# Graph network row sums: one addition of the whole width per step instead of two halves

**Profiler page.** The page is one execution under the profiler, slowest core; times in us unless marked ns, Lnnn a source line. Parts: engine busy times, 40 slices in busy tenths (PEclk is TensorE's granted clock), DMA queues, the critical chain, the costliest instruction groups (busy, mean ns, idle before and its releaser), DMA issues. The chain is left out here.

```text
span 10602.0 us, 123289 instructions
## 1 busy us (share of the span) xinstructions
PE 5325.8 (50%) x34145; PEld 3998.9 (38%) x34377; DVE 5290.3 (50%) x12105; ACT 1187.6 (11%) x1986; POOL 6878.8 (65%) x6550
## 2 busy tenths in 40 slices
PE   3355551114666455545555479996255553777500
PEld 2244441113555333333333355553244443444300
DVE  4866666618444566666666623332266663222114
ACT  1011110101333000000000023331100000112100
POOL 0177772477771677767777647777477773677772
PEclk8566655555777677767777679998677775888755
DMA  2022221000000333323333310000133332222214
GB/s 108 15 50 48 50 50 44 12 17 1 1 1 4 105 89 90 89 82 91 90 91 90 72 35 1 1 1 1 42 100 101 100 100 25 64 42 45 41 17 128
DMA packets 389632, 565.06 MB, mean 53 GB/s; under 512 B 167023, under 2 KB 273742, under 8 KB 387790
## 3 DMA queue, kind: packets, MB, share of 16 engines
q0 software_dynamic: 250752, 361.10, 14.1%
q1 hardware_dynamic: 106802, 170.09, 5.2%
q10 hardware_dynamic: 31900, 32.09, 0.9%
HBM read 476.22 MB, written 90.87 MB: 53 GB/s over the span
## 5 line engine op out<-in xcount | busy, mean ns | idle before, releaser
L1435 PE MATMUL ps_sum<-msg,hot 128*128 128x256 f32 (+1 forms) x3456 | 1282.6, 550 | 1336.6 <-DVE acc L1409 629.2
L1435 PEld LDWEIGHTS ps_sum<-msg,hot 128*128 128x128 f32 x3456 | 978.0, 291 | 1640.9 <-DVE acc L1409 667.1
L1298 POOL DMA_INDIRECT by_dst<-rec_src,hyper_slot x896 | 982.3, 1096 | 571.4 <-issue 278.9
L1298 POOL DMA_INDIRECT by_gat<-g_fields,slot_gat x1024 | 1005.1, 982 | 484.2 <-issue 484.2
L1323 POOL DMA_INDIRECT rows<-node_h,from_src x848 | 969.8, 1144 | 505.2 <-issue 272.5
L2450 POOL DMA_INDIRECT rows<-gat_table,from_i x1024 | 1015.1, 991 | 350.9 <-issue 311.7
L1323 POOL DMA_INDIRECT rows<-hyper_out,to_hyper x880 | 997.2, 1133 | 321.5 <-issue 282.3
L787 POOL DMA_INDIRECT by_src<-rec,slot x831 | 889.5, 1070 | 479.5 <-issue 243.5
L1323 POOL DMA_INDIRECT rows<-node_h,to_dst x880 | 870.6, 989 | 397.4 <-issue 281.6
L1409 DVE TENSOR_TENSOR acc<-acc,ps_sum 128x128 f32 x3520 | 871.3, 287 | 460.6 <-PE ps_sum L1435 437.3
L1435 PE MATMUL ps_sum<-rows,hot 128*128 128x256 f32 x1760 | 634.6, 538 | 558.4 <-DMA rows<-node_h,to_dst 542.8
(11 more groups left out here) (526 smaller groups left out, 11263.8 us busy)
## 6 DMA issues: line engine op xcount, KB each, us to landing
row_src<-rows_src SPq DMA_DIRECT2D x104, 256.0 KB
row_dst<-rows_dst SPq DMA_DIRECT2D x104, 256.0 KB
expert_y<-y_rows ACTq DMA_DIRECT2D x28, 896.0 KB, 4.1
y<-expert_y SPq DMA_DIRECT2D x28, 896.0 KB, 12.9
by_gat<-g_fields,slot_gat POOLq DMA_INDIRECT x1024
rows<-gat_table,from_i POOLq DMA_INDIRECT x1024
by_dst<-rec_src,hyper_slot POOLq DMA_INDIRECT x896
rows<-hyper_out,to_hyper POOLq DMA_INDIRECT x880, 2.7
```

Source lines behind the costliest of these rows:

```text
L1298: pool.indirect_dma_start(out=self.out, out_offset=bass.IndirectOffsetOnAxis(ap=self.slot[:, at:at + 1], axis=0), in_=self.fields[:, at, : ...
L1435: pe.matmul(ps[u][:, 0:width], hot[h][:, u, :], msg[h][:, u, 0:width], start=True, stop=True).then_inc(summed, 1)
```

**Timings so far.**

- Time, median of 3 runs: 10598.7 us (10592.91 to 10601.69)
- Profiled execution: time, span: 10603.98 us, 10602.0 us
- Busy: POOL, PE, DVE: 6878.8 us, 5325.8 us, 5290.3 us
- Hyperedge sum (3493 to 4736 us): POOL, DVE, PE busy: 958.62 us, 786.60 us, 629.45 us of 1243 us
- Node sum (4776 to 6060 us): POOL, DVE, PE busy: 984.83 us, 800.24 us, 652.16 us of 1284 us
- Edge sum (7657 to 8816 us): POOL, DVE, PE busy: 861.34 us, 699.07 us, 634.60 us of 1159 us

**Reference program.**

```python
# layer 0: 106,250 edges, 8 heads of 32, 1,250 hyperedges
msg1  = Binv[edge][:, None, None] * alpha[:, :, None] * x_i
out_e = jax.ops.segment_sum(msg1, edge, num_segments=num_edges)
msg2  = Dinv[node][:, None, None] * alpha[:, :, None] * out_e[edge]
out_n = jax.ops.segment_sum(msg2, node, num_segments=num_nodes)
...
# layer 1
h    = x @ weight
msgs = edge_weight[:, None] * h[col]
out  = jax.ops.segment_sum(msgs, row, num_segments=x.shape[0])
```

**Modification.** Each step's PSUM tile is added in one operation over all its columns (256, or 257 in the hyperedge sum, which also counts edges). An addition now waits until the one just before it has ended. The counts that TensorE waits for before it writes a PSUM tile again are halved to match.

```diff
                     for u in range(HALF):
                         dve.wait_ge(summed, i * BODY + (h * HALF + u + 1))
-                        for c, (lo, hi) in enumerate(((0, F // 2), (F // 2, width))):
-                            n = (h * HALF + u) * 2 + c
-                            if not (is_first(i) and n < 2):
-                                dve.wait_ge(added, i * (2 * BODY) + (n - 1))
-                            into = total[:, bass.ds(tiles[u], 1), lo:hi].rearrange("p a w -> p (a w)")
-                            dve.tensor_tensor(into, into, ps[u][:, lo:hi], ALU.add).then_inc(added, 1)
+                        n = h * HALF + u
+                        if not (is_first(i) and n == 0):
+                            dve.wait_ge(added, i * BODY + n)
+                        into = total[:, bass.ds(tiles[u], 1), 0:width].rearrange("p a w -> p (a w)")
+                        dve.tensor_tensor(into, into, ps[u][:, 0:width], ALU.add).then_inc(added, 1)
...
-                                pe.wait_ge(added, i * (2 * BODY) + 2 * (h * HALF + u + 1 - HALF))
+                                pe.wait_ge(added, i * BODY + (h * HALF + u + 1 - HALF))
```

**Estimate beforehand.** GpSimd's gathers and their issue were taken to bound the three row sums. Later masks added 26 us in the first two sums and 4 us in the third, giving 10,629 us, range 10,572 to 10,715 us.

**Outcome.** The edit hardly moved the run time (+0.34%).

The kernel became slower by 0.34%: 10634.38 us (10631.15 to 10642.08) against 10601.38 us (10589.32 to 10607.80), medians of seven runs each, ratio 1.0034 with a 95% interval of 1.0023 to 1.0046. Predicted were 10,629 us.

A forecast was written before the change was run, and what follows sets the result against it.

The forecast's parts named there:

- the additions are off the path: In the three row sums VectorE waits for rows; shortening additions alone returns well under 1 us per stage.
- they act through the time at which masks start: Additions reach GpSimd through phase: a gather issue starting during mask building took 1.12 us instead of 0.95 us.
- The length of a wide addition: One 256-column addition was taken as 0.424 us, from an addition of that width that also reads PSUM.
- The gap between dependent additions: Between waiting VectorE additions 0.12 us was assumed, making eight take 4.23 us, 0.18 us more than before.
- a later mask lengthens the held-up issue by as much: In the first two sums, a later mask start lengthens the stretched gather issue by the same time.
- the forecast 0.12 us: Loss taken per half in the first two sums, some of 0.18 us hiding behind the loop turn; 26 us over 216 halves.
- such a jump on the earlier side: Moving a mask over 0.2 us earlier would make it catch the gather issue before instead.
- the prediction's straight line: Each delay of the mask adds equally to the stretched issue, over 216 halves of the first two sums.
- The third sum: Its additions mostly follow matmuls, so only 4 us were added for it.
- The prediction's other side: Gap only 0.07 us, masks about 0.15 us earlier, issues shrink by 32 us: 10,567 us; faster by over 0.2%: 0.20.

**Why the prediction was right, and which step was off.**

**The main cause.** GpSimd's gather issues bound the sums, at 0.95 us each and 0.30 us between them. An issue that starts while VectorE builds a one-hot mask (1.22 us) ends 0.82 us after the mask, if that is later than its usual 0.95 us; so a mask costs time by where in the cycle of 1.25 us it starts. A loop turn has two halves, each of eight steps with one mask and eight additions. Eight additions with waits between them take longer than sixteen that overlap (4.85 us against 4.05), so the change moved the masks, and the issues of the first two sums took 38.2 us more (18.2 and 20.0 us); the kernel became 33 us slower. With masks cut to one column in those sums, the two kernels took 10526.65 and 10527.24 us: no difference is left.

**That the additions are off the path: right.** VectorE did 199 us less work in all and the kernel was 33 us slower. Ahead of the message operations of the first two sums (the multiplication of gathered rows with their weights) VectorE waited 911.9 us for gathered rows before (445.7 + 466.2) and still 790.7 us after (389.4 + 401.3).

**That they act through the time at which masks start: right, and shown in both directions.** Delaying the masks of the kernel before by about 0.4 us, with its additions unchanged, cost 85 us. Delaying those of the changed kernel by one more wait, by up to 0.23 us, made it about 90 us faster (10634.38 to 10535.44 us, less 11 us by which the kernel before differed between the two timings), and 0.55% faster than the kernel before. An effect that changes sign with the delay can't be a longer chain of work.

**The length of a wide addition: right.** 0.424 us was taken from another addition of that width; 0.421 and 0.422 us were measured.

**The gap between dependent additions: the term that was mis-sized.** The prediction took 0.12 us from a mask and the operation that depends on it. It was 0.21 us between additions. Eight additions take 8 x 0.422 + 7 x 0.21 = 4.85 us, not 4.23. In the trace nearly every addition (2,448 of 2,608 in the three sums) is preceded by an instruction of VectorE's sequencer that by the program only waits (21 ns) and by a register operation (57 ns); between mask and dependent operation there stands a single one of 40 ns that waits. That this makes the difference was read off the trace and not tried by itself. The Trainium skill, "VectorE: DVE Perf Modes", section "The DRAIN you can't avoid", says of eight copies that a semaphore after each costs nothing extra. It does not say whether one copy waited for another; here additions that do wait for one another start 0.63 us apart with 0.42 us of work, so the wait is not free.

**That a later mask lengthens the held-up issue by as much: right in one half of two.** Masks came 0.80 us (3.97 to 4.77) and 0.64 us (4.30 to 4.94) later, not 0.18 and less. In a cycle of 0.95 + 0.30 = 1.25 us, one half's mask had started 0.34 us behind an issue and had 0.91 us to the next: moved by 0.80 us it stayed in the same gap, and the issue that it holds up went from 1.12 to 1.92 us. The other half's mask had started 0.67 us behind an issue, with 0.58 us to the next: moved by 0.64 us it passed the start of the next issue, and its cost fell from 0.52 us to nothing. The mean loss of a half in the hyperedge sum therefore rose from (0.17 + 0.52) / 2 to (0.97 + 0) / 2, by 0.14 us, near the forecast 0.12 us. The prediction knew such a jump on the earlier side alone (over 0.2 us earlier, where that mask stood 0.34 us behind the issue), and left it out on the later side.

So direction and mechanism were foreseen, and the size was luck. With the right gap and the prediction's straight line, 0.72 us over 216 halves would have been 156 us and the forecast about 10,758 us, above its range of 10,572 to 10,715 us. That 10,629 us came so close to 10,634 us is owed to two errors that cancel: the gap taken too small, and the cycle left out.

**The third sum: right in being small.** 4 us were set aside, and its issues grew by 1.7 us; its additions wait mostly for matmuls (518.7 of 696.1 us of idle time before the additions to `acc`, the second sum's included).

**What would have been faster.** The prediction's other side was masks coming about 0.15 us earlier. The runs found the free place on the later side: masks that start 0.01 to 0.15 us after an issue began hold up nothing, and the kernel took 10535 us. More was left lying elsewhere: the operation that multiplies rows with their weights (2.29 us) holds up one issue in each half by 1.2 us in the mean, about 265 us in all and the same in both kernels, and nothing here tried to move it.

**What to carry to other kernels.**

Where an idle engine still shares something with the engine that bounds the stage, look at when its operations start relative to the bound engine's cycle, not at how much it works. Such an effect comes round again with each cycle: work out the shift modulo the cycle, for each kind of loop half by itself, and then try a wait or a reordering that parks the operation where it costs nothing. Before halving the number of operations, count what stands between dependent ones: here the overlap of neighbouring additions had hidden that gap.

**What the runs showed of the hardware.**

- A mask operation reads two tensors in SBUF, and it holds up a gather issue that starts after it (1.92 us against 0.95 us); an issue that started 0.06 us earlier was not held up (0.94 us). Nor was that mask itself, which started during the issue: it took 1.23 us against 1.22. The operation that multiplies rows with their weights, also with both inputs in SBUF, holds up an issue likewise (2.27 us). Additions, with one input in PSUM, held up none (0.94 to 0.96 us), at 128 and at 256 columns; an issue during such an addition of the changed kernel, in the edge sum:

```profile
8302.62 0.42 DVE L1408 TENSOR_TENSOR acc<-acc,ps_sum 128x256 f32 x1 [0.43 <-PE ps_sum L1434]
8302.64 0.95 POOL L1323 DMA_INDIRECT rows<-node_h,to_dst  x1 [0.30 <-issue]
```

  Held up as by a mask, this issue would have ended 0.82 us after the addition and taken 1.22 us.

- The Trainium skill, "SBUF — State Buffer", section "Who interferes with whom", says that a VectorE instruction with two SBUF inputs contends with a GpSimd instruction that reads SBUF, that one with at most one SBUF input, outside the modes that use two ports, does not, and that the order of issue decides who is blocked. The trace agrees for the gather issue, which by the program takes its row numbers from a tile in SBUF; that a VectorE operation behind an issue is blocked, the trace does not show (1.23 us against 1.22). A mask with one input in PSUM was not tried.
- What a mask costs can be worked out from these rows. A mask that starts m us behind the start of an issue holds up the next one by m + 1.22 + 0.82 - (1.25 + 0.95) = m - 0.16 us, and not at all below m = 0.16. The estimate gives 0.18, 0.51 and 0.97 us for m = 0.34, 0.67 and 1.13; measured were 0.17, 0.52 and 0.97 us. So the free place is 0.16 us wide in a cycle of 1.25 us, and just ahead of it, 0.12 us before the start of an issue, stands nearly the dearest one. A single wait that moved masks by up to 0.23 us was worth about 0.9% of the whole kernel.
